# Four graph layers on eight cores: layer norm's 1/std applied after the products, leaky ReLU in place in PSUM, orders and banks laid out anew

## The chip, the cores and the metric

The kernel runs on the 8 cores of one Trainium2 chip. Each core computes 8 of the 64 graphs, with no traffic between cores. The metric is the device time of the slowest core, in microseconds (us). The engines of a core are PE (TensorE, matmuls), DVE (VectorE), ACT (ScalarE), POOL (GpSimd) and SP (SyncE, which issues the loads and stores).

## The reference, cut to what matters

Every graph has 128 nodes with 256 features. Four layers follow one another, each with a residual:

```python
h = jnp.maximum(_layernorm(x, axis=-1), 0.0)          # (x - m) / sqrt(v + eps), then relu
x = x + _L0_gnn_ref(adj, h, ...)   # 4 heads: xl = h@W1; e = leaky_relu(asrc + adst, 0.2); masked softmax over axis 1
                                   # out = attn @ xl + b1, elu, then the same with one head and W2 ("B" in the kernel)
h = ...; x = x + _L1_gnn_ref(h, ...)   # "C": scores (hW+b) attn (hW+b)^T, masked softmax, elu
h = ...; x = x + _L2_gnn_ref(h, ...)   # "D": leaky 0.2 of e_src + e_dst, softmax, only the 16 largest kept, elu
h = ...; x = x + _L3_gnn_ref(h, ...)   # "E": leaky 0.1, softmax, elu
```

1/std is one positive number per node, and relu(s*y) = s*relu(y) for s > 0, so it may be applied to the rows of h, or to the rows of h@W.

## The kernel before, in words

Everything of a core stays on the chip: weights and graphs are loaded once (15 loads issued by SP, two small ones by ACT), and each graph goes through its steps alone. The order is written out by hand, as one list of calls per engine at the end of each engine's block; each engine runs its list strictly in order. A step waits for the semaphores of the steps that it needs, and a step of PE that writes a PSUM bank also waits, by its argument `after`, for the last reader of what lay in that bank. The table `BANK` says which of the 8 banks each step of each graph uses. Numbers in the lists are graphs, 0 to 7; x arrives in four loads of two graphs each (`x_in0` to `x_in3`), the last of them for graphs 6 and 7.

Layer norm of layer k and graph u: `statistics` (L1377), `mean_and_variance` (L1382), `variance_and_eps` (L1387) and `negative_mean` (L1392) on DVE; `reciprocal_std` (L351, var to the power -0.5) and `normalise` (L358, (x - mean) * rstd) on POOL; `turn_norm` (L605; `turn_norm_whole`, L593, for layer 1) transposes on PE; `relu_copy` (L985) on ACT takes the relu while it rounds the high half of h out of PSUM; `low_h` (L1438) on DVE makes the low half. A product with a weight (`features_times`) is three passes over high and low halves (L507).

Attention: `scores0` and `scores` put mask plus one score vector into a PSUM bank z. `scaled0` and `scaled` (L993, L1020) on ACT write relu(4z' + ...) of it to SBUF, one instruction a head; `leaky_and_maximum` (L1413) on DVE combines this with z from PSUM into the negated leaky ReLU in SBUF, and gives the row's extreme in the same instruction, one for each head; `exponentials0` and `exponentials` (L1001, L1028) on ACT read this from SBUF, write the exponentials there, and sum them. `turn_weights` transposes the weights, `copy_weights` copies them out, `attend` multiplies them with the values.

Further steps named below: `bias_values0` (L1294) adds the bias to the products of layer 0 as DVE takes them out of PSUM; `copy_values` (L1040) on ACT takes out the products of D and E; `add_residual` (L386, POOL) and `elu_sum` (L1521, DVE) end layers C, D and E; `attention_weights` (L365), `low_hid` (L377), `low_h1` (L371) and `weights_low` (L342) are POOL's other wide steps; `high_hid` (L1452) and `high_h1` (L1444) are casts on DVE, `keep_top` is L1512, and `columns` (L1306) are dot products of weights with attention vectors, of two SBUF inputs, which need the load `rows_in`.

Of the kernel before, what the change touches and what calls it, by code (L numbers as in the profile page):

```python
# [8 lines left out]
F32 = mybir.dt.float32  # L21
# [3 lines left out]
ALU = mybir.AluOpType  # L25
# [31 lines left out]

BANK = {
# [10 lines left out]
}  # L69

# [14 lines left out]


def graph_layers(nc, x, adj, w1, w1t, cols1, b1, w2, rows, wl, wlt, bl, alt, w3, w4, out):
    with ExitStack() as ctx:
# [38 lines left out]

# [6 lines left out]

# [11 lines left out]

# [14 lines left out]

# [8 lines left out]
        nmean = each("nmean", [G])  # L170
# [15 lines left out]

# [19 lines left out]

# [45 lines left out]
        def rise(slope):  # L252

            return (1 - slope) / slope

# [22 lines left out]
        def _(sp):  # L278
# [6 lines left out]

# [16 lines left out]
            for u in range(GRAPHS):  # L302
                p, g = where(u)
                sp.wait_ge(*done("tE", u))
                sp.dma_start(out[u], res[4][:, p, g, :]).then_inc(sem("stored"), 16)
            sp.wait_ge(sem("stored"), 16 * GRAPHS)

        @block.gpsimd
        def _(pool):
# [13 lines left out]

# [21 lines left out]

# [7 lines left out]

            def normalise(k, u):
                p, g = where(u)
# [24 lines left out]


# [12 lines left out]
            normalise(0, 0)  # L394
            normalise(0, 1)
            reciprocal_std(0, 2)
            reciprocal_std(0, 3)
            normalise(0, 2)
            normalise(0, 3)
            reciprocal_std(0, 4)  # L400
            reciprocal_std(0, 5)
            normalise(0, 4)
            normalise(0, 5)
            attention_weights(0)
            reciprocal_std(0, 6)
            normalise(0, 6)
            reciprocal_std(0, 7)
            attention_weights(1)
            weights_low(2)
            attention_weights(2)  # L410
            low_hid(0)
            normalise(0, 7)
            attention_weights(3)
            low_hid(1)
            attention_weights(4)
            attention_weights(5)
            weights_low(3)
            weights_low(4)
            low_hid(2)
            low_hid(3)  # L420
            low_hid(4)
            reciprocal_std(1, 0)
            attention_weights(6)
            low_hid(5)
            normalise(1, 0)
            attention_weights(7)
            reciprocal_std(1, 1)
            normalise(1, 1)
            low_hid(6)
            low_h1(0)  # L430
            reciprocal_std(1, 2)
            low_hid(7)
            normalise(1, 2)
            reciprocal_std(1, 3)
            reciprocal_std(1, 4)
            normalise(1, 3)
            normalise(1, 4)
            reciprocal_std(1, 5)
            normalise(1, 5)
            low_h1(1)  # L440
            low_h1(2)
            reciprocal_std(1, 6)
            add_residual("C", 0)
            normalise(1, 6)
            add_residual("C", 1)
            reciprocal_std(2, 0)
            normalise(2, 0)
            reciprocal_std(1, 7)
            normalise(1, 7)
            reciprocal_std(2, 1)  # L450
            normalise(2, 1)
            add_residual("C", 2)
            low_h1(3)
            add_residual("C", 3)
            reciprocal_std(2, 2)
            add_residual("C", 4)
            normalise(2, 2)
            add_residual("C", 5)
            reciprocal_std(2, 3)
            reciprocal_std(2, 4)  # L460
            normalise(2, 3)
            normalise(2, 4)
            add_residual("D", 0)
            reciprocal_std(2, 5)
            normalise(2, 5)
            add_residual("C", 6)
            reciprocal_std(3, 0)
            add_residual("C", 7)
            normalise(3, 0)
            reciprocal_std(2, 6)  # L470
            add_residual("D", 1)
            normalise(2, 6)
            reciprocal_std(2, 7)
            reciprocal_std(3, 1)
            normalise(2, 7)
            normalise(3, 1)
            add_residual("D", 2)
            add_residual("D", 3)
            reciprocal_std(3, 2)
            add_residual("D", 4)  # L480
            normalise(3, 2)
            add_residual("D", 5)
            reciprocal_std(3, 3)
            reciprocal_std(3, 4)
            normalise(3, 3)
            add_residual("D", 6)
            reciprocal_std(3, 5)
            normalise(3, 4)
            normalise(3, 5)
            add_residual("E", 0)  # L490
            reciprocal_std(3, 6)
            add_residual("D", 7)
            normalise(3, 6)
            add_residual("E", 1)
            reciprocal_std(3, 7)
            normalise(3, 7)
# [1431 lines left out]
```

## Time and profile before

| | us |
|---|---|
| runs: median of 3 | 140.1 |
| runs: lowest, highest | 139.55, 141.63 |
| profiled execution, slowest core (its own time as the profile gives it, from first to last instruction) | 138.4 |
| profiled execution, fastest core | 135.3 |
| busy: PE, PE weight loads | 119.6, 106.4 |
| busy: DVE, ACT, POOL | 107.7, 97.5, 85.8 |

The profile is of one execution, on its slowest core. Busy times are unions of the instructions' spans; neighbouring instructions of one engine overlap in the record, so a short instruction's duration is longer than the distance from its start to the start of the next one. That distance is called the pitch below. The profile states no time around the span; the runs' median is 1.7 us above it.

### The profile page before, as it was taken

The page shows a single profiled execution, that of the slowest core. Times are in us where ns is not written, and L with a number is a line of the kernel's source. Part 1 is how long each engine was busy: PE and PEld are TensorE (multiplying, and loading weights), DVE is VectorE, ACT ScalarE, POOL GpSimd, SP SyncE. Part 2 cuts the span into 40 slices and gives each one's busy share as a digit, 9 for nine tenths or more (in the row PEclk, how much of TensorE's full clock was granted, in tenths as well). Part 3 has the DMA queues.
Part 4 walks back from the last instruction along what each step waited for, and adds up shares of the span by engine and source line. Part 5 has one row for each costly group of instructions (what it writes and reads, how often), then busy time and mean ns, then how long its engine had stood idle before and what let it go on. Part 6 is the DMA issues. An engine that isn't in the chain of part 4 may idle for free.

```text
span 138.4 us, 3018 instructions; the slowest of 8 cores (135.3 to 138.4 us)
## 1 busy us (share of the span) xinstructions
PE 119.6 (86%) x829; PEld 106.4 (77%) x829; DVE 107.7 (78%) x491; ACT 97.5 (70%) x342; POOL 85.8 (62%) x120
## 2 busy tenths in 40 slices
PE   6949999649999799999999999988988897897940
PEld 5639989529999687999999999988968673595620
DVE  1358479198899998996888759598999999987342
ACT  3032148635899849889916865777898899999990
POOL 3504207083780568898499597659876649995270
PEclk9985699986999999999999999999999999999996
DMA  3999887100000000000000000000000000011113
GB/s 85 209 319 255 245 314 214 32 2 0 2 0 5 2 0 0 0 7 0 0 0 5 0 2 7 0 0 0 0 0 5 2 0 2 0 38 43 38 62 127
DMA packets 6815, 7.00 MB, mean 51 GB/s; under 512 B 784, under 2 KB 6416, under 8 KB 6672
## 3 DMA queue, kind: packets, MB, share of 16 engines
q1 hardware_dynamic: 6384, 6.82, 17.0%
q8 instruction: 7, 0.11, 0.3%
q10 hardware_dynamic: 416, 0.01, 0.2%
q14 instruction: 8, 0.07, 0.1%
HBM read 5.77 MB, written 1.05 MB: 49 GB/s over the span
## 4 chain that ended last, share of the span: by engine, by line
PE 33%; DVE 21%; POOL 13%; SPq 10%; DMA 9%; ACT 6%; issue 5%; ACTq 1%; DVEq 0%; POOLq 0%
PE ps L507 26%; DMA res<-in_x 9%; SPq L283 8%; POOL res L386 6%; DVE scratch L1306 5%; POOL norm L358 4%; POOL rstd L351 3%; DVE work L1413 2%; ACT work L1055 2%; DVE res L1521 2%; DVE work L1294 2%; PE ps L693 1%; DVE split L1438 1%; PE ps L605 1%; PE ps L593 1%
## 5 line engine op out<-in xcount | busy, mean ns | idle before, releaser
L507 PE MATMUL ps<-w_s,split 128*128 128x258 f32 (+1 forms) x288 | 43.6, 301 | 1.0 <-DVE split L1438 0.5
L507 PEld LDWEIGHTS ps<-w_s,split 128*128 128x128 f32 x288 | 38.4, 198 | 2.6 <-issue 2.2
L351 POOL TENSOR_TENSOR rstd<-vare,minus_half 128x1 f32<-128x1 f32 x32 | 19.6, 620 | 18.6 <-DVE vare L1387 18.4
L386 POOL TENSOR_TENSOR res<-res,work 128x256 f32<-128x256 f32 x24 | 17.8, 744 | 9.4 <-ACT work L1055 9.3
L358 POOL TENSOR_SCALAR norm<-res,nmean,rstd 128x256 f32<-128x256 f32 x32 | 19.4, 611 | 0.8
L507 PE MATMUL ps<-val,work 128*128 128x256 f32 x64 | 19.4, 394 | 0.6 <-DVE val L1294 0.4
L1377 DVE BATCH_NORM_STATS2 stats<-res 128x6 f32<-128x256 f32 x32 | 12.9, 416 | 5.9 <-DMA res<-in_x 5.7
L365 POOL TENSOR_TENSOR work<-work,rden 128x512 f32<-128x512 f32 x8 | 8.4, 1052 | 13.3 <-DVE rden L1425 13.3
L1521 DVE SCALAR_TENSOR_TENSOR res<-work,res 128x256 f32<-128x256 f32 x24 | 11.9, 506 | 4.4 <-POOL res L386 3.2
L1413 DVE CUSTOM_DVE_ANT_0 work<-ps,work 128x128 f32<-128x128 f32 x56 | 13.7, 281 | 1.9 <-ACT work L1020 1.3
L1001 ACT ACTIVATE work<-work,nmax 128x128 f32<-128x128 f32 x32 | 12.4, 395 | 1.5 <-DVE nmax L1413 1.4
L377 POOL TENSOR_TENSOR split<-work,split 128x512 fp32r<-128x512 f32 x8 | 10.5, 1318 | 3.8 <-DVE split L1452 3.8
L1055 ACT ACTIVATE work<-ps,rden 128x256 f32<-128x256 f32 x24 | 11.3, 483 | 0.6 <-PE ps L507 0.4
L1438 DVE SCALAR_TENSOR_TENSOR split<-ps,split 128x256 fp32r<-128x256 f32 x24 | 9.8, 412 | 2.3 <-ACT split L985 2.2
L507 PEld LDWEIGHTS ps<-val,work 128*128 128x128 f32 x64 | 9.8, 190 | 2.0 <-issue 1.5
L1062 ACT ACTIVATE work<-ps,rden 128x256 f32<-128x256 f32 x24 | 11.2, 489 | 0.0
L605 PE MATMUL ps<-ident,norm 128*128 128x128 f32 x48 | 9.4, 293 | 2.0 <-POOL norm L358 1.7
L1028 ACT ACTIVATE work<-work,nmax 128x128 f32<-128x128 f32 x24 | 9.6, 402 | 1.6 <-DVE nmax L1413 1.6
L993 ACT ACTIVATE work<-ps,work 128x128 f32<-128x128 f32 x32 | 8.8, 384 | 2.5 <-PE ps L632 2.5
L693 PE MATMUL ps<-ident,work 128*128 128x128 f32 x32 | 8.5, 282 | 2.1 <-DVE work L1512 1.1
L985 ACT ACTIVATE split<-ps 128x256 fp32r<-128x256 f32 x24 | 9.1, 386 | 1.3 <-PE ps L605 1.3
L1306 DVE CUSTOM_DVE_ANT_0 scratch<-w_in,rows_s 128x256 f32<-128x256 f32 x16 | 9.7, 651 | 0.0
(98 smaller groups left out, 286.1 us busy)
## 6 DMA issues: line engine op xcount, KB each, us to landing
res<-in_x SPq DMA_DIRECT2D x4, 256.0 KB, 8.5
w_in<-in_w SPq DMA_DIRECT2D x2, 512.0 KB, 9.0
rows_s<-in_rows SPq DMA_DIRECT2D x1, 1024.0 KB, 12.7
out<-res SPq DMA_DIRECT2D x8, 128.0 KB, 1.8
w1t_in<-in_w1t SPq DMA_DIRECT2D x1, 512.0 KB, 7.2
adj_s<-in_adj SPq DMA_DIRECT2D x1, 512.0 KB, 8.6
w_in<-in_w SPq DMA_DIRECT2D x2, 256.0 KB, 12.6
b_s<-in_b SPq DMA_DIRECT2D x1, 256.0 KB, 11.4
```

The costliest lines, as they stand in the source:

```text
L351: nc.gpsimd.tensor_tensor(rstd[:, p, g:g + 1], vare[:, p, g:g + 1], minus_half[:, :], ALU.pow)\
L358: nc.gpsimd.tensor_scalar(norm[:, p, g, :], res[k][:, p, g, :], nmean[:, p, g:g + 1], rstd[:, p, g:g + 1], ALU.add, ALU.mult).then_inc(sem ...
L386: nc.gpsimd.tensor_tensor(res[k + 1][:, p, g, :], res[k][:, p, g, :], pos(p, g), ALU.add)\
L507: return nc.tensor.matmul(out_, lhsT, rhs, start=start, stop=stop)
L1001: ins = nc.scalar.activation(attn0(g, p)[:, h, :], attn0(g, p)[:, h, :], ACT.Exp, scale=-1.0, bias=nmax0[:, p, g, h:h + 1], accum_out=den0 ...
L1055: nc.scalar.activation(pos(p, g), bank(f"o{X}", u)[:, 0:DIM], ACT.Relu, scale=rden[:, p, g:g + 1])\
L1062: nc.scalar.activation(elu(p, g), bank(f"o{X}", u)[:, 0:DIM], ACT.Exp, scale=rden[:, p, g:g + 1])\
L1306: return nc.vector.tensor_tensor_reduce(scratch, w, v, factor, 0.0, ALU.mult, ALU.add, into)\
L1377: nc.vector.bn_stats(stats[:, p, g, :], res[k][:, p, g, :]).then_inc(sem(f"stat{k}"), 1)
L1413: return nc.vector.tensor_tensor_reduce(out_, z, out_, -slope, LARGEST, ALU.add, ALU.min, largest)
L1438: nc.vector.scalar_tensor_tensor(out=hT[:, p, LOW, :, mine], in0=chunks(bank(f"tr{k}", u)[:, 0:DIM]), scalar=0.0, in1=hT[:, p, HIGH, :, mi ...
L1521: nc.vector.scalar_tensor_tensor(out=new, in0=elu(p, g), scalar=1.0, in1=new, op0=ALU.min, op1=ALU.add)\
```

## The change

It alters five things.

1. `normalise` goes from POOL to DVE. For layers 0, 2 and 3 it is max(x - mean, 0), which needs no 1/std; for layer 1 it is (x - mean) * rstd and waits for `reciprocal_std`. `negative_mean` goes.
2. 1/std of layer 0 is applied in `bias_values0`, of layers 2 and 3 in `copy_values`; both now wait for `reciprocal_std`, which stays on POOL.
3. `relu_copy` is a plain copy, and `low_h` a plain subtraction.
4. `scaled0` and `scaled` are a Prelu that reads z from PSUM and writes it back in place. The maximum is a reduce over z in PSUM, one for all four heads in layer 0; the exponentials read z from PSUM. Bank z is so held until the exponentials are done: `after` names `ex`, `exB`, `exD`, `exE` where it named `mx`, `mxB`, `mxD`, `mxE`.
5. The lists of all four engines and the table `BANK` are laid out anew. The 15 loads keep their order, and the stores too.

```diff
-            def normalise(k, u):                                   # POOL
-                pool.wait_ge(*done(f"pow{k}", u))
-                pool.wait_ge(*done(f"nm{k}", u))
-                nc.gpsimd.tensor_scalar(norm[:, p, g, :], res[k][:, p, g, :], nmean[:, p, g:g + 1],
-                                        rstd[:, p, g:g + 1], ALU.add, ALU.mult).then_inc(sem(f"norm{k}"), 1)
-            def negative_mean(k, u):                               # DVE
-                nc.vector.tensor_scalar(nmean[:, p, g:g + 1], mv[:, p, g, 0:1], -1.0, None, ALU.mult)...
+            def normalise(k, u):                                   # DVE
+                dve.wait_ge(*done(f"aggr{k}", u))
+                if k == 1:
+                    dve.wait_ge(*done("pow1", u))
+                    nc.vector.tensor_scalar(norm[:, p, g, :], res[k][:, p, g, :], mv[:, p, g, 0:1], rstd[:, p, g:g + 1],
+                                            ALU.subtract, ALU.mult).then_inc(sem("norm1"), 1)
+                else:
+                    nc.vector.tensor_scalar(norm[:, p, g, :], res[k][:, p, g, :], mv[:, p, g, 0:1], 0.0,
+                                            ALU.subtract, ALU.max).then_inc(sem(f"norm{k}"), 1)
...
-                    ins = nc.scalar.activation(attn0(g, p)[:, h, :], cols(bank("z", u), h), ACT.Relu,
-                                               scale=rise(SLOPE_L0), bias=score(val0(g, p), 1, h))
+                    ins = nc.scalar.activation(cols(bank("z", u), h), cols(bank("z", u), h), ACT.Prelu,
+                                               bias=score(val0(g, p), 1, h), alpha=SLOPE_L0)
...
-                    ins = nc.scalar.activation(attn0(g, p)[:, h, :], attn0(g, p)[:, h, :], ACT.Exp, scale=-1.0,
+                    ins = nc.scalar.activation(attn0(g, p)[:, h, :], cols(bank("z", u), h), ACT.Exp,
...
             def copy_values(X, u):
                 act.wait_ge(*done(f"w{X}", u))
-                nc.scalar.activation(val[:, p, g, :], bank(f"w{X}", u)[:, 0:DIM + 2], ACT.Copy)...
+                act.wait_ge(*done(f"pow{LAYER[X]}", u))
+                nc.scalar.activation(val[:, p, g, :], bank(f"w{X}", u)[:, 0:DIM + 2], ACT.Identity,
+                                     scale=rstd[:, p, g:g + 1]).then_inc(sem(f"wc{X}"), 1)
...
-                tt(val0(g, p)[:, half, :], bank(name, u)[:, 0:HALF], b1_s[:, half, :], ALU.add)...
+                dve.wait_ge(*done("pow0", u))
+                nc.vector.scalar_tensor_tensor(out=val0(g, p)[:, half, :], in0=bank(name, u)[:, 0:HALF], scalar=rstd[:, p, g:g + 1],
+                                               in1=b1_s[:, half, :], op0=ALU.mult, op1=ALU.add)...
...
             def maximum0(u):
-                for h in range(HEADS):
-                    ins = leaky_and_maximum(attn0(g, p)[:, h, :], cols(bank("z", u), h), SLOPE_L0, nmax0[:, p, g, h:h + 1])
+                nc.vector.tensor_reduce(nmax0[:, p, g, :], bank("z", u).rearrange("p (h n) -> p h n", h=HEADS), AX.X, ALU.max,
+                                        negate=True).then_inc(sem("mx"), 1)
...
             def maximum(X, u):
-                leaky_and_maximum(prob(p, g), bank(f"z{X}", u)[:, 0:NODES], SLOPE[X], nmax[:, p, g:g + 1])\
+                nc.vector.tensor_reduce(nmax[:, p, g:g + 1], bank(f"z{X}", u)[:, 0:NODES], AX.X, ALU.max, negate=True)\
```

Two places of DVE's new list matter below. Around the last load of x, the old list has `maximum0(1)`, `statistics(0, 6)`, `statistics(0, 7)`, `mean_and_variance(0, 6)`, `reciprocal0(0)`. The new list has ahead of `statistics(0, 6)` also `reciprocal0(0)`, `(1)`, `(2)`, `bias_values0(0, 2)`, `(0, 3)`, `(1, 3)`, `maximum0(2)`, `low_h(0, 4)` and `columns(2, 0)`, and PE's new list turns and attends graphs 0, 1 and 2 (`turn_weights0`, `attend0`) before it touches graph 6. For layer 1 the new list has `variance_and_eps(1, 6)` with `normalise(1, 6)` straight behind it.

POOL's new list is the old one without its 32 `normalise`, with a few steps exchanged.

## Rows read from the trace of the kernel before

**Rows 1.** The page: the chain that ended last, by engine.

```profile
PE 33%; DVE 21%; POOL 13%; SPq 10%; DMA 9%; ACT 6%; issue 5%; ACTq 1%; DVEq 0%; POOLq 0%
```

**Rows 2.** Windows by stage: window, length, busy (count) PE PEld DVE ACT POOL, PEclk, DMA, GB/s.

```profile
14.54:27.25 12.71, 11.81 (x79) 10.94 (x78) 7.75 (x38) 7.65 (x29) 2.65 (x5) 0.93 0.66 208
27.25:53.00 25.75, 21.70 (x165) 20.12 (x166) 24.37 (x106) 18.65 (x66) 15.00 (x14) 0.93 0.01 2
53.00:88.00 35.00, 34.93 (x283) 33.33 (x282) 28.85 (x127) 25.70 (x93) 28.26 (x35) 1.00 0.01 2
88.00:114.28 26.28, 23.91 (x173) 20.93 (x172) 24.59 (x122) 22.58 (x82) 18.38 (x28) 1.00 0.00 1
114.28:126.39 12.11, 9.77 (x62) 7.14 (x61) 11.46 (x54) 11.29 (x41) 11.47 (x19) 1.00 0.06 21
126.39:138.40 12.01, 6.13 (x33) 4.24 (x33) 4.45 (x16) 8.28 (x31) 4.29 (x6) 0.89 0.20 68
```

**Rows 3.** Timeline at the last load of x: start, us, engine, line, idle before.

```profile
27.25 0.75 DVE L1377 BATCH_NORM_STATS2 stats<-res 128x6 f32<-128x256 f32 x2 [3.19 <-DMA res<-in_x]
28.00 0.14 DVE L1425 RECIPROCAL rden<-den 128x4 f32<-128x4 f32 x1
28.23 1.04 POOL L365 TENSOR_TENSOR work<-work,rden 128x512 f32<-128x512 f32 x1 [4.89 <-DVE rden L1425]
29.42 0.63 PE L641 MATMUL ps<-ident,work 128*128 128x128 f32 x4 [3.06 <-POOL work L365]
```

**Rows 4.** Groups by line and form: busy us, mean ns, idle before.

```profile
L1413 DVE CUSTOM_DVE_ANT_0 work<-ps,work 128x128 f32<-128x128 f32 x56 | 13.7, 281 | 1.9 <-ACT work L1020 1.3 <-ACT work L993 0.4
L1476 DVE TENSOR_REDUCE nmax<-ps 128x1 f32<-128x128 f32 x8 | 2.2, 281 | 0.4 <-PE ps L507 0.3
L358 POOL TENSOR_SCALAR norm<-res,nmean,rstd 128x256 f32<-128x256 f32 x32 | 19.4, 611 | 0.8
L1452 DVE CAST split<-work 128x512 fp32r<-128x512 f32 x8 | 4.7, 600 | 0.0
L1028 ACT ACTIVATE work<-work,nmax 128x128 f32<-128x128 f32 x24 | 9.6, 402 | 1.6 <-DVE nmax L1413 1.6
L1028 ACT ACTIVATE work<-ps,nmax 128x128 f32<-128x128 f32 x8 | 2.9, 367 | 2.4 <-DVE nmax L1476 2.3
L1040 ACT ACTIVATE val<-ps 128x258 f32<-128x258 f32 x16 | 6.3, 395 | 1.1 <-PE ps L507 1.1
L1055 ACT ACTIVATE work<-ps,rden 128x256 f32<-128x256 f32 x24 | 11.3, 483 | 0.6 <-PE ps L507 0.4
L947 ACT ACT_TABLE_LOAD x1 | 1.3, 1283 | 1.7 <-PEq L1919 1.7
```

**Rows 5.** Timeline of DVE: pitches of a 128-wide, a 512-wide and a 1-wide step.

```profile
43.46 0.28 DVE L1413 CUSTOM_DVE_ANT_0 work<-ps,work 128x128 f32<-128x128 f32 x1
43.67 0.68 DVE L1431 SCALAR_TENSOR_TENSOR work<-work,ps 128x512 f32<-128x512 f32 x1
44.27 0.41 DVE L1358 SCALAR_TENSOR_TENSOR b_s<-rows_s,ps 128x256 f32<-128x256 f32 x1
4.75 0.22 DVE L1392 TENSOR_SCALAR nmean<-mv 128x1 f32<-128x1 f32 x2
```

**Rows 6.** DVE beside wide POOL steps: one meeting, then a line's min/median/max ns.

```profile
89.19 1.27 POOL L371 TENSOR_TENSOR split<-hT_whole,split 128x512 fp32r<-128x512 f32 x1
89.26 1.48 DVE L1521 SCALAR_TENSOR_TENSOR res<-work,res 128x256 f32<-128x256 f32 x1 [0.75 <-POOL res L386]
L1452 DVE CAST split<-work x8: 410/422/1176, 38.0 to 70.3; 128x512 fp32r<-128x512 f32 x8
```

**Rows 7.** POOL's `normalise` alone: stretch, length, busy (count), PEclk, DMA, GB/s.

```profile
114.28:126.39 12.11, 3.54 (x6) 1.00 0.06 21
```

**Rows 8.** Timeline: the layer norm of the last graph.

```profile
124.71 0.14 DVE L1387 TENSOR_SCALAR vare<-mv 128x1 f32<-128x1 f32 x1
125.69 0.55 POOL L358 TENSOR_SCALAR norm<-res,nmean,rstd 128x256 f32<-128x256 f32 x1
```

More of the change, by code:

```diff
@@ L1559, in _ @@
             mean_and_variance(0, 4)
-            low_h(0, 3)
+            maximum0(0)
+            normalise(0, 4)
+            maximum0(1)
+            variance_and_eps(0, 4)
             mean_and_variance(0, 5)
-            variance_and_eps(0, 4)
             copy_t1()
             variance_and_eps(0, 5)
-            wv_low()
-            negative_mean(0, 4)
-            negative_mean(0, 5)
-            maximum0(0)
-            bias_values0(1, 2)
+            maximum0(2)
+            normalise(0, 5)
@@ L1570, in _ @@
+            bias_values0(0, 3)
+            reciprocal0(0)
+            low_h(0, 4)
+            bias_values0(1, 3)
             copy_c()
-            maximum0(1)
+            reciprocal0(1)
+            reciprocal0(2)
+            columns(2, 0)
             statistics(0, 6)
             statistics(0, 7)
+            columns(2, 1)
+            maximum0(3)
+            low_h(0, 5)
+            bias_values0(0, 4)
+            bias_values0(1, 4)
             mean_and_variance(0, 6)
-            reciprocal0(0)
+            mean_and_variance(0, 7)
@@ L1592, in _ @@
-            bias_values0(0, 4)
-            bias_values0(0, 5)
-            reciprocal0(2)
-            low_h(0, 6)
-            high_hid(0)
-            negative_mean(0, 7)
-            m_low()
-            columns(3, 0)
-            maximum0(3)
-            maximum0(4)
-            maximum0(5)
-            elu0(1)
+            normalise(0, 6)
+            high_hid(0)
+            high_hid(1)
+            reciprocal0(3)
+            bias_values0(0, 5)
+            elu0(2)
+            low_h(0, 6)
@@ L1614, in _ @@
+            normalise(0, 7)
+            m_low()
+            bias_values_b(0)
+            maximum0(5)
+            low_h(0, 7)
+            elu0(3)
+            maximum0(6)
+            bias_values_b(1)
+            reciprocal0(5)
             bias_values0(0, 7)
-            columns(4, 1)
-            reciprocal0(5)
+            high_hid(3)
+            reciprocal0(6)
             maximum("B", 0)
-            bias_values0(1, 7)
-            bias_values_b(1)
-            reciprocal("B", 0)
-            elu0(2)
@@ L1716, in _ @@
[L1716 to L1726 removed]
+            low_h(2, 1)
+            bias_values_c(5)
+            reciprocal("C", 5)
+            normalise(1, 7)
+            elu_sum("C", 2)
@@ L1751, in _ @@
+            normalise(2, 4)
             variance_and_eps(2, 4)
-            low_h(2, 2)
+            first_eight(0)
+            reciprocal("D", 0)
+            reciprocal("D", 1)
+            without_eight(0)
+            first_eight(1)
+            next_eight(0)
+            without_eight(1)
+            keep_top(0)
+            next_eight(1)
             elu_sum("C", 5)
+            keep_top(1)
+            maximum("D", 2)
+            statistics(2, 5)
             negative_maximum_c(6)
-            statistics(2, 5)
@@ L1756, in _ @@
-            maximum("D", 1)
+            low_h(2, 4)
+            first_eight(2)
+            reciprocal("D", 2)
+            without_eight(2)
+            negative_maximum_c(7)
+            next_eight(2)
+            maximum("D", 3)
+            bias_values_c(6)
             reciprocal("C", 6)
-            negative_maximum_c(7)
+            reciprocal("C", 7)
+            keep_top(2)
+            reciprocal("D", 3)
+            first_eight(3)
             mean_and_variance(2, 5)
-            negative_mean(2, 5)
@@ L1796, in _ @@
             statistics(3, 1)
-            without_eight(3)
+            variance_and_eps(2, 7)
+            first_eight(4)
+            normalise(2, 7)
+            without_eight(4)
             low_h(2, 6)
-            next_eight(3)
+            next_eight(4)
+            reciprocal("D", 4)
+            keep_top(4)
+            maximum("D", 5)
+            low_h(2, 7)
             mean_and_variance(3, 1)
-            variance_and_eps(2, 7)
-            reciprocal("D", 3)
+            elu_sum("D", 2)
@@ L1869, in _ @@
-            statistics(3, 7)
-            reciprocal("E", 2)
-            mean_and_variance(3, 7)
-            negative_mean(3, 7)
-            variance_and_eps(3, 7)
+            statistics(3, 7)
+            reciprocal("E", 3)
+            mean_and_variance(3, 7)
+            normalise(3, 7)
+            variance_and_eps(3, 7)
+            low_h(3, 5)
+            low_h(3, 6)
             elu_sum("E", 1)
-            maximum("E", 3)
+            low_h(3, 7)
             maximum("E", 4)
-            low_h(3, 6)
```

1160 lines of the change are left out of this document (545 added, 615 removed), and 32 rows, old and new, of the table BANK.

## The prediction, made before the changed kernel ran

> **What bounds the kernel now.** I read the windows by stage first, then the chain of waits, then the groups and the timeline where the two disagree with a simple story. A kernel of this kind can tell about 2% from no change: below 137.3 us is faster, above 142.9 us slower, against the median of 140.1. The windows [rows 2] show five regimes after the loads begin. Up to 27.25 us the last load of x sets the pace. From 27.25 to 53 DVE is busy for 24.37 of 25.75 us and leads. From 53 to 88 PE is busy for 34.93 of 35.00: nothing that the other engines save there can be seen. From 88 to 126.39 no engine is alone: DVE is busy for 24.59 + 11.46 = 36.05 of 38.39 us, and in the last 12.11 of it POOL for 11.47 and ACT for 11.29. From 126.39 on the last graphs drain with nobody full. The chain by engine [rows 1] agrees: PE 33%, DVE 21%, and POOL 13%, although POOL is the least busy of the four; it is on the chain because layer norm goes DVE, POOL, POOL, PE for every graph. So a change pays if it takes DVE work out of 27 to 53 and 88 to 126, starts PE earlier, or shortens the drain. The sum is made against the profiled span of 138.4 us; the median is 1.7 above it, and I add 1.7 at the end.
>
> **Part 1, the order at the last load.** DVE waits 3.19 us for x of graphs 6 and 7, with the reciprocal of graph 0 (28.00), and through it POOL's weights (28.23) and PE's transposes (29.42), queued behind; PE so stands idle for 3.06 us [rows 3]. In the new list the reciprocals of graphs 0, 1 and 2 and six more DVE steps come ahead of that wait, and PE's list has the transposes and products of graphs 0 to 2 before graph 6. At the pitches of rows 5 (0.60 for 512 columns, 0.21 for 128, so 0.33 for 256 between them) the nine moved steps are 3 x 0.08 + 3 x 0.33 + 0.60 + 0.33 + 4 x 0.33 = 3.5 us, enough to fill 3.19. The `columns` step among them waits for another late load, `rows_in`; if that came last it would be the same stall under another name, so the bounds are 0 and -3.2. I take **-3.0**, as the reciprocal itself no longer stands behind either load. SP and the loads are as before; the two loads of ACT too.
>
> **Part 2, what DVE gains and loses.** Removed: 32 `negative_mean`, each a pitch of 0.22 - 0.14 = 0.08 [rows 5], 2.6 us. The eight four-fold maxima of layer 0, at 4 x 0.21 = 0.84, become one reduce of 512 columns out of PSUM, at 0.60 by the 512-wide step [rows 5]: -0.24 x 8 = 1.9 us. The 24 single ones become a reduce of 128, which takes 281 ns as the old step does [rows 4]: nothing. Added: 32 `normalise` of 256 columns, SBUF to SBUF, one input. The nearest row is the cast, 422 ns for 512 columns [rows 6], so 256 columns take about what a 128-wide step takes, a pitch of 0.21; if it ran at the other rate it would be 0.33. 32 x 0.21 = 6.7 (bound 10.6). `low_h` and `bias_values0` change form, not width: 0 (bounds -0.5 and +1). Net so far 6.7 - 2.6 - 1.9 = +2.2.
>
> Then there is POOL beside it. A DVE step with wide SBUF operands that meets a wide POOL step waits for its end: the sum at 89.26 takes 1.48 us where POOL's step began at 89.19 and took 1.27, and casts go from 422 ns to 1176 [rows 6]. The Trainium skill, page "SBUF — State Buffer", section "SBUF: two separate sides", states it as an exclusive lock on a port pair that GpSimd shares with such VectorE instructions, whole instruction against whole instruction. By that rule the change carries 32 steps from the one side of the lock to the other, and puts DVE, which leads, on the losing side. The trace agrees as far as these rows go. The mean cast loses 600 - 422 = 0.18 us [rows 4, 6]. POOL gives up 19.4 us of wide steps [rows 4], so I take 0.11 for each `normalise`, +3.5, and give 2.5 back for the wide DVE steps that are left and meet POOL less (about 56 of them, losing 0.15, a third of it saved). DVE's total is +3.2; its bounds, with delays of 0 and of the full 0.75, are about -0.3 and +25.
>
> Of DVE's time the share that leads is (24.4 + 36.1) of a total near 108 [rows 2], 56%: **+1.8** on the path. The rest lies under PE's 35 us. The new stall, `normalise(1, 6)` straight behind its variance, with elements of POOL's power between (0.55 to 1.0 us each), lies there too; uncovered, three such stalls would cost 2 us.
>
> **Part 3, what POOL gives back.** In 114.28 to 126.39 POOL's `normalise` is 3.54 us [rows 7] of a stretch that POOL fills. DVE has 0.65 idle there and 1.69 in the stretch before it [rows 2], 2.3 together: once POOL is out of the way DVE ends it. I take half, **-1.2** (bounds 0 and -2.3).
>
> **Part 4, the last graph.** From its variance at 124.71 to the end of its norm at 126.24 [rows 8] are 1.5 us, which become one DVE step of about 0.25: **-1.3**. 1/std is then needed only after the product.
>
> **Part 5, ACT.** The exponentials now read PSUM: 367 against 402 ns [rows 4], 56 of them, -2.0. `copy_values` gets a per-row scale, as the take-out with `rden` has: 483 against 395 [rows 4], 16 of them, +1.4. Prelu written back to PSUM is shown nowhere; between 0.03 less and 0.03 more each, +-1.7 for 56. ACT is full only in the stretch before the drain. **0** (bounds +-1.5). In all: 138.4 - 3.0 + 1.8 - 1.2 - 1.3 = 134.7, and 136.4 with the 1.7.
>
> **The rivals.**
> - *More than I count.* The new lists are free of 32 POOL steps, so DVE's idle 2.3 us vanish, its delays come out near 0 (Part 2 ends at -0.2 on the path) and the start gives all 3.2: 138.4 - 3.2 - 0.2 - 2.3 - 1.3 = 131.4, 133.1 with the 1.7. For it: DVE meets 30% less of POOL's wide steps. Against: POOL is busy for 28 of PE's 35 us anyway.
> - *The gain is swallowed.* `columns` waits for `rows_in` as DVE did for x (Part 1 gives 0), and Part 3 gives nothing as DVE is full: 138.4 + 1.8 - 1.3 = 138.9, 140.6 by the median. For it: DVE has only 6% idle from 88 on.
> - *Slower: POOL delays the new DVE steps.* Place: 88 to 126, where DVE leads. Price: at the full 0.75 a step, 32 steps are 24 us, less 2.5, plus 2.2, of which 56% is +13.3; with the gains of 5.5 that is +7.8, 147.9. It decides from the point where DVE adds 8.3 on the path (2.8 beyond the gains), a mean delay of 0.47 a step. Midway, at 0.6, it gives 145. Against: the mean cast shows 0.18. This is also where the page's rule, read as "every such step meets POOL", would put the time.
> - *Banks.* z is held through the exponentials, four of which follow each other at about 0.39 in layer 0, 1.6 us more for each graph. If PE waits for that once in each of the four layers of the fullest stage, 4 x 1.0 are lost of its 35 us: 140.4. Against: it has eight banks, and steps that wait carry other steps' names.
> - *Tables.* One table load serves Relu, Copy, Identity and Exp now [rows 4]. If Prelu needed another, some 28 runs of Prelu would cost two loads of 1.28 each, 72 us: 208.
>
> **How the numbers follow.** Forecast 0.46, at 136.4 (own range 133.8 to 138.8, faster in 0.33, same in 0.13); more than counted 0.19, all faster; swallowed 0.18, all same; slower by POOL 0.11, of it 0.10 slower, 0.01 same; banks 0.04, of it 0.01 slower; tables 0.02, slower. Faster 0.33 + 0.19 = 0.52; slower 0.10 + 0.01 + 0.02 = 0.13, and I move 0.02 from same to slower as lists written anew can miss in ways that no row shows: same 0.33, slower 0.15. The range leaves out the slow cases and the best twentieth: 131.0 to 141.8.
>
> **What would show it.** PE without its idle 3.06 us near 27, and the first layer-0 transposes of weights at 24 to 26 us; POOL's share of busy down by some 19 us and from 13% of the chain to under 5%; `normalise` on DVE at about 0.28 us undisturbed, its mean under 0.45 us; DVE's busy total at 108 to 112; the 512-wide reduce at 0.68; one table load. Wrong: a mean `normalise` above 0.7 us, a stall at `columns`, idle PE between the end of a product and an `after` on `ex`, or DVE idle in 88 to 126 as much as before.

## The result: 146.2 us, slower by 3.5%

The kernel after takes 146.16 us (median of 4 runs, 144.21 to 147.27) and the kernel before 140.67 in the same comparison: the ratio is 1.035, its 95% interval 1.027 to 1.042. The forecast was 136.4 us, its range ended at 141.8, so it missed by 10 us and on the wrong side.

The slowest of eight cores jumps by a few us from run to run. Where I compare kernels or stages below I therefore also use the mean of the eight cores' spans ("mean span"): 142.0 us after against 136.3 to 136.6 before, +5.5. Ratios, their intervals and mean spans are of runs in the faster of the chip's two states, the medians are of all runs, and of the columns of the table below only old_both_bank's is from a slow execution.

The page of after, busy time and the chain that ended last:

```profile
PE 120.2 (84%) x829; PEld 106.0 (74%) x829; DVE 114.2 (80%) x411; ACT 97.9 (69%) x342; POOL 66.8 (47%) x88
...
DVE 42%; PE 25%; ACT 12%; issue 10%; DMA 7%; POOL 2%; SPq 1%; DVEq 1%; ACTq 0%
```

POOL gave up 19.0 us and left the chain (13% in [rows 1]), as foreseen. DVE, with 80 instructions fewer, is busy for 6.5 us more and doubles its share of the chain. What POOL gave up did not shorten the whole; what the new load of DVE cost, the experiments below separate.

Two of the windows of [rows 2], now for after (columns as there, core 7):

```profile
53.00:88.00 35.00, 32.50 (x254) 30.23 (x253) 27.71 (x86) 20.79 (x73) 18.73 (x20) 1.00 0.01 2
114.28:126.39 12.11, 10.24 (x68) 7.83 (x67) 12.11 (x60) 11.62 (x44) 6.02 (x10) 1.00 0.04 13
```

The line to read is 53 to 88: PE ran 254 matmuls there and 283 before, and is no longer full (32.50 of 35.00). This is the stretch under which the prediction hid 44% of DVE's new work.

Counting matmuls shows where the time goes better than busy shares. Both kernels issue 829; the table gives the moment at which TensorE had issued a share of them, averaged over the eight cores of one profiled execution, and for the other kernels, which the experiments introduce, the difference to before (minus is ahead):

| share | before, us | after | new_late | old_norm | old_norm_thin | old_leaky_bank | old_both_bank | old_late2 |
|---|---|---|---|---|---|---|---|---|
| 20% | 35.2 | -1.6 | -2.4 | -0.5 | -0.1 | +0.2 | +1.1 | -1.0 |
| 30% | 46.3 | -1.3 | -2.1 | -0.2 | +0.1 | +2.1 | +3.2 | -2.3 |
| 35% | 52.1 | +2.0 | -3.1 | -0.2 | +0.1 | +1.2 | +2.3 | -2.7 |
| 45% | 62.1 | +2.6 | -1.9 | +0.9 | +1.1 | +1.2 | +2.9 | -2.9 |
| 70% | 88.0 | +6.4 | +4.7 | +1.6 | +1.1 | +1.5 | +3.6 | -1.8 |
| 85% | 106.9 | +6.7 | +5.1 | +2.2 | +1.0 | +1.5 | +4.2 | -1.4 |
| 100% | 131.5 | +5.5 | +4.0 | +3.4 | +0.9 | +1.2 | +4.9 | -1.5 |

After leads by 1.6 us at 35, falls 3.3 back between 46 and 52, and 3.8 more between 62 and 88. (The new lists issue the matmuls in another order, so equal counts are not exactly equal work; with each matmul counted by its usual length the last figure is 3.5.) The first loss is mainly one hole. VectorE's timeline of after (start, duration):

```profile
42.42 0.41 DVE L1261 CUSTOM_DVE_ANT_0 scratch<-w_in,rows_s 128x256 f32<-128x256 f32 x1
42.77 1.48 DVE L1261 CUSTOM_DVE_ANT_0 scratch<-w_in,rows_s 128x256 f32<-128x256 f32 x1
...
45.28 1.25 DVE L1261 CUSTOM_DVE_ANT_0 scratch<-w_in,rows_s 128x256 f32<-128x256 f32 x1
46.46 1.48 DVE L1261 CUSTOM_DVE_ANT_0 scratch<-w_in,rows_s 128x256 f32<-128x256 f32 x1
...
48.22 0.34 DVE L1352 TENSOR_SCALAR norm<-res,mv 128x256 f32<-128x256 f32 x1
```

and POOL's and TensorE's beside it:

```profile
41.23 2.73 POOL L367 TENSOR_TENSOR split<-work,split 128x512 fp32r<-128x512 f32 x2
45.12 1.13 POOL L355 TENSOR_TENSOR work<-work,rden 128x512 f32<-128x512 f32 x1 [1.15 <-DVE rden L1383]
46.21 1.45 POOL L340 TENSOR_TENSOR w_s<-w_in,w_s 128x516 fp32r<-128x516 f32 x1
...
48.71 0.65 PE L558 MATMUL ps<-ident,norm 128*128 128x128 f32 x2 [2.81 <-DVE norm L1352]
```

The eight dot products of `columns` for layers D and E stand in a row, and `normalise` of graph 7 behind them. Three take 1.25 to 1.48 us, the others 0.39 to 0.42. Each stretched one overlaps a wide POOL step and ends within 0.3 us of its end, as in [rows 6]. TensorE has nothing else in its list and idles for 2.81 us. In 42 to 52 us it was busy for 7.17 to 7.21 us on every core of after and for 8.52 to 8.73 before, and on seven of the eight cores of after its granted clock was at half speed (1.2 GHz instead of 2.4) for 3.4 us, beginning within 1.5 us after the idle.

### The profile page after: what moved, and what is told of

The parts are those of the page before. It is cut to its first block, busy times and chain, and to the rows that moved or that the text cites. A ratio compares the mean times of both kernels' runs of the same rounds, so it can differ in the third digit from the quotient of the medians.

```text
span 142.5 us, 2913 instructions; the slowest of 8 cores (141.4 to 142.5 us)
## 1 busy us (share of the span) xinstructions
PE 120.2 (84%) x829; PEld 106.0 (74%) x829; DVE 114.2 (80%) x411; ACT 97.9 (69%) x342; POOL 66.8 (47%) x88
## 3 DMA queue, kind: packets, MB, share of 16 engines
HBM read 5.77 MB, written 1.05 MB: 48 GB/s over the span
## 4 chain that ended last, share of the span: by engine, by line
DVE 42%; PE 25%; ACT 12%; issue 10%; DMA 7%; POOL 2%; SPq 1%; DVEq 1%; ACTq 0%
PE ps L463 20%; DMA w1t_in<-in_w1t 7%; DVE res L1477 5%; DVE stats L1331 4%; DVE scratch L1261 4%; DVE norm L1352 3%; DVE split L1252 3%; ACT work L954 3%; ACT ps L946 2%; DVE work L1389 2%; DVE nmax L1426 2%; DVE split L1408 2%; PE ps L558 2%; DVE res L1444 2%; DVE work L1456 2%
## 5 line engine op out<-in xcount | busy, mean ns | idle before, releaser
L463 PE MATMUL ps<-w_s,split 128*128 128x258 f32 (+1 forms) x288 | 44.5, 302 | 0.6 <-DVE split L1252 0.4
L463 PEld LDWEIGHTS ps<-w_s,split 128*128 128x128 f32 x288 | 39.0, 200 | 2.6 <-DVE split L1252 1.7
L348 POOL TENSOR_TENSOR rstd<-vare,minus_half 128x1 f32<-128x1 f32 x32 | 18.7, 595 | 39.6 <-DVE vare L1341 39.6
L982 ACT ACTIVATE work<-ps,nmax 128x128 f32<-128x128 f32 x32 | 11.8, 372 | 6.7 <-DVE nmax L1432 3.7
L1477 DVE SCALAR_TENSOR_TENSOR res<-work,res 128x256 f32<-128x256 f32 x24 | 12.4, 522 | 3.6 <-POOL res L374 1.8
L946 ACT ACTIVATE ps<-ps,work 128x128 f32<-128x128 f32 x32 | 8.7, 354 | 5.9 <-PE ps L585 5.9
L954 ACT ACTIVATE work<-ps,nmax 128x128 f32<-128x128 f32 x32 | 11.5, 424 | 1.0 <-DVE nmax L1377 1.0
L558 PEld LDWEIGHTS ps<-ident,norm 128*128 128x128 f32 x48 | 5.9, 153 | 8.0 <-issue 7.6
L1252 DVE TENSOR_TENSOR split<-ps,split 128x256 fp32r<-128x256 f32 x24 | 9.7, 411 | 1.3 <-ACT split L938 1.1
L988 ACT ACTIVATE work<-ps 128x128 f32<-128x128 f32 x32 | 8.6, 290 | 2.2 <-PE ps L646 2.1
```

Source lines behind the costliest of these rows:

```text
L348: nc.gpsimd.tensor_tensor(rstd[:, p, g:g + 1], vare[:, p, g:g + 1], minus_half[:, :], ALU.pow)\
L463: return nc.tensor.matmul(out_, lhsT, rhs, start=start, stop=stop)
L558: ins = nc.tensor.transpose(cols(bank(f"tr{k}", u), c, P), norm[:, p, g, c * P:(c + 1) * P], ident[:, :])
L946: ins = nc.scalar.activation(cols(bank("z", u), h), cols(bank("z", u), h), ACT.Prelu, bias=score(val0(g, p), 1, h), alpha=SLOPE_L0)
L954: ins = nc.scalar.activation(attn0(g, p)[:, h, :], cols(bank("z", u), h), ACT.Exp, bias=nmax0[:, p, g, h:h + 1], accum_out=den0[:, p, g, h ...
L982: nc.scalar.activation(prob(p, g), z, ACT.Exp, bias=nmax[:, p, g:g + 1], accum_out=den[:, p, g:g + 1])\
```

## The experiments

Kernels called old_ are the kernel before with one edit, new_ the kernel after with one edit. Ratios are to the kernel before in the same comparison, with the 95% interval.

**The change in halves, in the old lists.** old_leaky puts the leaky ReLU in place with one maximum over four heads:

```diff
- relu(...) -> SBUF ; leaky_and_maximum x4 ; exp(-SBUF)
+ Prelu z -> z (PSUM) ; tensor_reduce max x1 ; exp(z)      # and after=("mx*", u) -> ("ex*", u)
```

> The kernel before with the leaky ReLU alone changed: Prelu in place in PSUM, one reduce over four heads, exponentials from PSUM, every wait on a maximum for a bank turned into a wait on the exponentials; lists and banks as before, except that ACT takes the exponentials of E, graph 0, ahead of the take-out of D, graph 7. Theory 1 (the new lists and banks lose the time): the new operations are neutral or a little good, 138.5 to 141.5. Theory 2 (the operations load DVE and hold the banks): DVE saves some 2 us of work here, so faster by 0 to 2 us unless PE waits for the banks; if the held banks are what costs, 143 or more with PE idle before steps whose wait names an exponential.

143.50 us, 1.025 (1.021 to 1.030). TensorE had no stall of this size at that place before; now the waits of old_leaky in 110 to 118 us (engine, line, what it waited for: total, times, longest) say

```profile
PE ps L507 <- ACT work L1029: 2.1, 1, 2.1
```

`values("D", 7)` takes the bank that the scores of graph 0 in layer E now hold until their exponentials. So I handed five banks on in another order:

```diff
- values("D",7, after=("exE",0)) ; values("E",1, after=("eD",2)) ; attend("D",5, after=("lo2",7)) ...
+ values("D",7, after=("eD",2)) ; values("E",1, after=("lo2",7)) ; ... turn_weights("E",0, after=("exE",0))
```

> The kernel before with the leaky ReLU in place in PSUM as in the run old_leaky, but with five PSUM banks around the values of graph 7 in layer D handed on in another order, so that TensorE doesn't wait there for the exponentials of graph 0 in layer E, and ScalarE's list stays as it was. If old_leaky's 3.4 us came from that one place: 139.5 to 140.8. Rival, holding the bank of the scores through the exponentials costs at many places, or the maximum and the exponentials themselves are dearer: 142.5 to 143.5 as before.

141.73 us, 1.017 (1.008 to 1.026). The mean span is 1.7 us over before's, where old_leaky's is 3.5 over it: about half of the loss was the order of these five banks, together with ScalarE's order at that place, which is again that of before. The rest is lost in layer 0 (+1.2 in the table by 52 us, next to nothing after), where z is held through four exponentials and TensorE waits for them. Its waits in 25 to 56 us, for `exponentials0`, 2.8 us on every core, which before doesn't have:

```profile
PE ps L530 <- ACT work L1024: 2.8, 3, 1.2
```

VectorE's saving (105.6 us busy against 107.7) is not seen in the time.

old_norm puts 1/std behind the products and `normalise` on VectorE:

```diff
- POOL: (x + nmean) * rstd          DVE: negative_mean
+ DVE: max(x - mean, 0), layer 1: (x - mean) * rstd ; rstd as scale of the take-outs
```

> The kernel before with the layer norm alone changed: subtraction and relu on DVE where the negated mean was made, 1/std behind the products; layer 1's step stands a few DVE steps behind its variance; lists and banks as before otherwise. Theory 1 (lists and banks): 137 to 141, as the norm leaves POOL and the chain from DVE to PE gets shorter. Theory 2 (DVE cannot take 32 more steps): DVE busy rises by 6 to 8 us and the time by 3 to 5, to 143 to 145.

143.99 us, 1.031 (1.024 to 1.038). VectorE's busy total is 114.5 us against 107.7, the mean span 4.2 us longer.

> Both changes of the operations (layer norm's 1/std behind the products with the normalise on VectorE, and leaky ReLU in place with one maximum over four heads) in the lists of the kernel before, with the five banks around the values of graph 7 in layer D handed on in another order. old_norm cost 4.2 us in the mean span of the eight cores and old_leaky_bank 1.7. If the two add up, 145 to 147 us, and then the new lists and banks as a whole are worth nothing or a little beside them; rival: they overlap, 143.5 to 144.5, and the new lists themselves cost 1.5 us or more.

That is both edits together: 145.0 us, 1.033 (1.028 to 1.038), mean span +4.8. So the operations alone, in lists not made for them, cost within 1 us of the whole change, and the intervals of the two ratios overlap: neither a gain nor a loss of the new order is seen in the sum.

**Load or place?** Two runs cut `normalise` to 2 columns:

```diff
- tensor_scalar(norm[:, p, g, :], res[k][:, p, g, :], ...)
+ tensor_scalar(norm[:, p, g, 0:2], res[k][:, p, g, 0:2], ...)     # the rest set to 0.7 once
```

> The changed kernel with its 32 normalise steps on VectorE cut from 256 columns to 2 (the other columns of the tile are set to 0.7 once while the first loads are under way, so that part of the computation is left out). Lists and banks stay as they are. Load theory: those steps take 14.5 us of VectorE (24 of mean 375 ns and 8 of mean 724 ns), and over half of it leads; cut to some 70 ns each they leave 12 us fewer, so 139 to 142 us against about 145.5. Rival, the lists and banks as written anew are what costs: the steps stand where they stood and wait as before, so under 1.5 us comes back, 144 to 146.

145.09 us, 1.036 (1.027 to 1.044), so by the metric no faster than after (1.035); the mean span is 1.4 us shorter than after's. The expectation held an error: a step of 2 columns is not 70 ns. Groups by tile of the thin kernel, then of after (min/median/max ns):

```profile
L1353 DVE TENSOR_SCALAR norm<-res,mv x24: 203/219/740, 5.1 to 130.0; 128x2 f32<-128x2 f32 x24
L1350 DVE TENSOR_SCALAR norm<-res,mv,rstd x8: 269/288/1244, 64.6 to 94.5; 128x2 f32<-128x2 f32 x8
```

```profile
L1352 DVE TENSOR_SCALAR norm<-res,mv x24: 333/345/711, 4.7 to 129.2; 128x256 f32<-128x256 f32 x24
L1349 DVE TENSOR_SCALAR norm<-res,mv,rstd x8: 396/413/1380, 63.4 to 94.0; 128x256 f32<-128x256 f32 x8
```

Two thirds of a step's duration stay, and even a 2-column one is stretched to 1.2 us. In the mean over the cores the 32 steps occupy VectorE for 8.6 us instead of 12.5. But the dots, `high_hid` and `keep_top` became 1.4 us longer together, so without the 1.8 us in which the edit sets the other columns once, at the start, VectorE's whole fell by 2.2 us and not by 4. In the old lists:

> The run old_norm (lists of before, normalise on VectorE, 1/std behind the products) with its 32 normalise cut from 256 columns to 2, the other columns set once to 0.7, so that this part of the computation is left out. Load theory: old_norm's 3.9 us are VectorE's 12 us more of work and the delays in it, and 2.5 us or more come back (140 to 141.5). Rival, the steps cost by their place (VectorE waits in order for what they need, and the steps behind them wait too): under 1 us comes back, 143 to 144.

141.73 us, 1.010 (1.006 to 1.015): the median is 2.3 us under old_norm's, the mean span 2.0, for 3.7 us taken from VectorE's whole. So the load is a cause in both lists, and at about the same rate: 1.4 us of mean span for 2.2 in the new ones, 2.0 for 3.7 in the old. What stays against before, 4.1 us of mean span in the new lists and 2.3 in the old, is not the width of these steps; in the old lists it arises from 57 us on (+1.1 in the table by 62).

**POOL's wide steps.** Residual sums and low halves cut to 2 columns, `attention_weights` left:

> The changed kernel with POOL's wide steps cut to 2 columns (24 residual sums of mean 762 ns, 8 low halves of 512 columns of mean 1335 ns, 4 of layer 1 of mean 1396 ns; the numbers that they should give are left out; the eight products with the attention weights stay). Delay theory (VectorE steps wait for the end of a wide POOL step, 12.6 us of such delay in all in the trace of after): most of the delay goes, some 56% of it on the path, so 138 to 141 us, the mean of the normalise of layers 0, 2 and 3 falls from 375 to about 330 ns and the stretched dot products from 1.3-1.5 us to 0.41. Rival, the plain load of VectorE and not the delay: under 2 us comes back (143.5 to 146), although the stretched steps are short again.

> Control for new_thin_pool: the kernel before with the same steps of POOL cut to 2 columns (24 residual sums, 8 low halves of 512 columns, 4 of layer 1; their numbers are left out), its 32 normalise of 256 columns stay on POOL. new_thin_pool came out 7.4 us under the kernel after. If it is the change that made the kernel sensitive to POOL's wide steps (more VectorE steps that meet them), this one gains clearly less, 2 to 4.5 us (135.5 to 138). Rival: both kernels lose as much to them, and the delay is no cause of the difference: 6 us or more, 132 to 134.

New 138.74 us and old 134.72 (ratio 0.960, 0.953 to 0.966). In mean spans after gains 7.5 us, before 5.3, which lies between what the two theories had foreseen. Both kernels pay for POOL's wide steps (for meetings as well as for the waits for POOL's results, which this edit doesn't separate); the change makes it 2.2 us dearer. 3.2 us of difference stay without them. The mean `normalise` of layer 1 fell from 724 to 488 ns.

**The hole.** new_early7 moves `normalise(0, 7)` up behind `normalise(0, 6)`:

> The changed kernel with one DVE step moved: the norm of layer 0, graph 7, straight behind that of graph 6, ahead of the eight dot products of the weights of D and E. Theory 1 (lists): the hole of 3.0 us in PE at 46 to 49 us goes, and the half clock after it; 142.5 to 144.5. Theory 2 (DVE load): DVE has as much to do as before, PE's hole only moves, 145.5 to 147.

144.49 us, 1.034 (1.028 to 1.039), with after's ratio within its interval, and a mean span 0.5 us shorter than after's: TensorE then waits 1.9 us for the next thing behind the dots, `m_low`. Then the dots themselves were moved:

```diff
- columns(3,0) columns(3,1) ... columns(4,0) columns(4,1)           # at 42 us
+ columns(3,*) behind reciprocal("B",4), columns(4,*) behind reciprocal("C",1) and variance_and_eps(1,6)
```

> The changed kernel with the eight dot products for the score columns of layers D and E moved from 42 to 48 us, where VectorE is full and normalise of graph 7 stands behind them, to VectorE's idle stretches at 70 and 81 us; the rounding of those weights on ScalarE and POOL's low halves move with them. List theory: TensorE's one wait of 3 us for that normalise goes, and half of the eight dots' 6 us reaches the end: 141 to 143.5 us. Rival: VectorE was as full with other work, and what comes back at 48 us is lost again by 88: 144.5 to 146.

145.22 us, 1.033 (1.025 to 1.041), the mean span 1.4 us shorter than after's. The hole is closed: 5.1 us ahead of after at 52 us in the table, of which 1.7 are left at 88. It loses 6.6 us between 62 and 88, after 3.8. The difference is mostly my placing: TensorE is idle for 4.3 us in that stretch, 2.1 in after, and 1.6 of them are one wait for a bias step behind the moved dots. The same moves in the old lists:

> The kernel before with the same eight dot products moved from 38 to 50 us to VectorE's idle stretches at 71 to 81 us, with the rounding and the low halves of those weights. If VectorE's work in 27 to 53 us sets the end, as the prediction had it: 1.5 to 3 us less, 137 to 138.5. Rival: the lists of before fit their own timing so closely that a moved step costs elsewhere what it gives there, as in old_start: 139.5 to 142.

140.4 us, 1.000 (0.996 to 1.004). It was 3.6 us ahead at 57 us and gave 3 back by 88, of it 1.6 to 2.0 us on every core in three or four waits of TensorE for `bias_values_b`, which stands behind moved dots. One of them, VectorE of old_late, core 1 (start, duration):

```profile
65.11 1.50 DVE L1306 CUSTOM_DVE_ANT_0 scratch<-w_in,rows_s 128x256 f32<-128x256 f32 x1
...
66.55 0.41 DVE L1294 TENSOR_TENSOR val<-ps,b_s 128x258 f32<-128x258 f32 x1
```

and TensorE behind it:

```profile
67.11 0.29 PE L680 MATMUL ps<-ident,val 128*128 128x128 f32 x1 [0.98 <-DVE val L1294]
```

> As old_late, but seven of the eight dot products of 0.41 us put one by one into VectorE's idle stretches of 0.6 to 1.5 us between 62 and 89 us of the kernel before, none of them ahead of a bias_values_b step. old_late was 3.6 us ahead of before at 57 to 67 us and gave 3 back by 83, in three waits of TensorE for bias_values_b behind the dots. If those waits are the reason: 2 to 3 us less than before, 137 to 138.5. Rival, the stage is full and gives the lead back in any case: 139.5 to 140.5.

139.31 us, 0.989 (0.977 to 1.0005), mean span 0.7 us shorter: at best 1%, and the interval just reaches no change. It keeps 1.5 of a lead of 2.9 in the table. That is the best version that I have.

**Part 1 alone.** reciprocal, one bias step and two low halves ahead of the last statistics:

> The kernel before with Part 1 alone and smaller: reciprocal of graph 0, one bias step and the two low halves of graphs 4 and 5 stand ahead of the statistics of graphs 6 and 7 in VectorE's list; nothing else is changed. If the start is worth what it saves (the span of every core of before follows the landing of its last x), 1.5 to 2.5 us less: 137.6 to 138.6. Rival: what is saved at 27 us is swallowed by VectorE, which is full up to 53 us, and the time stays at 139.8 to 140.5.

143.09 us, 1.024 (1.017 to 1.031): the low halves wait for TensorE, which waits for the weights behind the reciprocal. The statistics came 3.4 us later, and the whole rest of the kernel, to the last `elu_sum`, 1.6 to 1.8 us later. Without the low halves, on top of old_late2:

> old_late2 with Part 1 done so that VectorE waits for nothing but x: the reciprocal of graph 0 and two bias steps whose products are there stand ahead of the statistics of graphs 6 and 7 (old_start had two low halves in that place, which wait for TensorE). If the start is worth something once the later stage doesn't swallow it: 1 to 2 us under old_late2, 137 to 138.5, and faster than both kernels. Rival: the lead is given back between 62 and 126 us and the time is old_late2's, 139 to 140.5.

141.33 us, 1.009 (1.003 to 1.014), so again slower than without it: `statistics(0, 6)` begins at 28.1 us in the mean over the cores, 25.5 in old_late2. VectorE (core 1) waits for TensorE instead of x:

```profile
29.15 0.77 DVE L1294 TENSOR_TENSOR work<-ps,b_s 128x260 f32<-128x260 f32 x2 [0.96 <-PE ps L507]
```

**`normalise` on POOL after all.** Three runs put it back there, written as on VectorE: new_poolnorm (all layers), old_fold_pool (old lists, where it stood) and new_pool1 (layer 1 alone).

> The changed kernel with the normalising step given back to POOL, in front of its 1/std (behind it in layer 1), all else as changed. Theory 1 (lists and banks): still 144 to 147, or slower, as each norm takes 0.55 us on POOL instead of 0.35 on DVE. Theory 2 (DVE is overloaded): DVE busy falls from 114 to about 102 us and the time to 140 to 142.

> The kernel before with 1/std behind the products, but with the subtraction of the mean left on POOL, ahead of the power (layers 0, 2, 3) or behind it (layer 1); the 32 negative_mean steps of VectorE go. This is the fold alone without the 32 wide steps on VectorE. If it is those steps on VectorE that cost: no slower than before, 138 to 140.5, as VectorE loses 2.6 us of work and gains about 1 in bias_values0. Rival, the fold itself costs (the take-outs wait for the power, and are dearer): 142 to 144.

> The changed kernel with the normalise of layer 1 alone (8 steps, the ones that still need 1/std first) put back on POOL, each straight behind its reciprocal_std; lists otherwise as they are. Hop theory: in after TensorE falls from 2.6 to 6.4 us behind the kernel before between 62 and 88 us (mean of eight cores) because VectorE, in order, waits for POOL's power ahead of each of these steps and meets POOL's wide steps in them (1.33 and 1.38 us instead of 0.41); without them 1.5 to 3 us come back: 142.5 to 144.5. Rival: the order of the other steps in that stage costs it: 145 to 146.5.

169.67 us (1.213), 147.29 us (1.045, 1.036 to 1.054) and 148.78 us (1.061, 1.052 to 1.069). All three were spoilt by a thing I hadn't thought of. POOL's groups of old_fold_pool:

```profile
L363 POOL TENSOR_SCALAR norm<-res,mv 128x256 f32<-128x256 f32 x24 | 28.7, 1202 | 17.5 <-DVE mv L1389 17.4
```

The same width with add and mult takes 611 ns in [rows 4] (there the mean also comes from a tile of its own). Written with the negative mean and add:

> As new_pool1, but POOL's normalise of layer 1 in the form of the kernel before (add the negative mean, then multiply; 560 ns there), because subtract and multiply took POOL 1257 ns for the same 256 columns in old_fold_pool; 8 negative_mean steps of VectorE come back. If new_pool1 was slow by that form alone, 3 to 4 us of its loss go: 144.5 to 146 us. If the wait for the power ahead of the steps on VectorE is what costs between 62 and 88 us, another 1.5 to 3: 142 to 144. Rival, POOL's places in the new list don't suit it: 147 or more.

145.11 us, 1.037 (1.030 to 1.045): the form was 3.7 us of new_pool1. Against after (1.035) nothing is won by the metric. That doesn't clear VectorE's wait for POOL's power, as one wait was exchanged for another. In the stretch of 62 to 88 us (from 45% to 70% of the matmuls) TensorE is idle for 2.1 us on every core of after, for at most 0.3 in before. The longest such wait of after (core 7):

```profile
78.59 1.29 POOL L361 TENSOR_TENSOR split<-hT_whole,split 128x512 fp32r<-128x512 f32 x1
78.70 1.33 DVE L1349 TENSOR_SCALAR norm<-res,mv,rstd 128x256 f32<-128x256 f32 x1 [0.19 <-POOL rstd L348]
...
80.02 0.27 DVE L1432 TENSOR_REDUCE nmax<-ps 128x1 f32<-128x128 f32 x1
80.33 0.37 ACT L982 ACTIVATE work<-ps,nmax 128x128 f32<-128x128 f32 x1 [1.67 <-DVE nmax L1432]
...
80.84 0.70 PE L463 MATMUL ps<-val,work 128*128 128x256 f32 x2 [0.92 <-ACT work L982]
```

`normalise(1, 5)` waits for POOL's power, then meets POOL's `low_h1` and takes 1.33 us where an undisturbed one takes 0.41. The maximum of graph 1 in layer C is queued behind it, the exponentials wait for the maximum, and TensorE for them. On this core VectorE waits 1.95 us in all for the power ahead of four of these eight steps, and three of the eight take 1.05 to 1.38 us. In new_pool1b these waits of TensorE are gone, and in their place it waits 2.0 us for `low_h1`, `low_hid`, `attention_weights` and the norm on POOL.

## Why the prediction was wrong, by its own steps

**Part 1, -3.0: failed, and at its first step.** The reciprocals of graphs 1 to 4 ended 3.0 to 6.3 us earlier in the mean over the cores, but that of graph 0 only 0.2, and TensorE began to transpose layer 0's weights at 29.1 us in the mean, 29.0 before, not at 24 to 26. And the 3.19 us of [rows 3] are a wait of one core. In before VectorE waited for x of graphs 6 and 7 on three cores (0.58, 1.57 and 3.19 us); on cores 1 and 3 it ran into the load without a wait, here core 1,

```profile
28.25 0.75 DVE L1377 BATCH_NORM_STATS2 stats<-res 128x6 f32<-128x256 f32 x2
```

and both still ended at 138.2 us, 0.2 short of the slowest. A metric that takes the slowest core can't gain 3 us from one core's wait. After led by 1.6 us of TensorE's work at 35 us; by 52 us it was gone. The steps moved ahead also put off `statistics(0, 6)`, from 26.6 us in the mean over the cores to 32.1. In before every core ends 110.0 to 111.2 us behind the start of this step, in after 109.3 to 110.4, so a core that is late here is late at its end. That putting it off is a cause isn't shown: old_both_bank has it at 26.3 us and is about as slow as after.

**Part 2, +1.8: the term that was mis-sized most.** `normalise` has a pitch of 0.30 us in layers 0, 2 and 3 and 0.66 in layer 1 (means over all cores), 24 x 0.30 + 8 x 0.66 = 12.5 us against 32 x (0.21 + 0.11) = 10.2; I had taken 0.21 from the cast's rate for a step whose undisturbed pitch is 0.26 (0.32 in layer 1). `bias_values0` takes 477 ns against 418 (+0.9), where I had 0. The other terms came near: the maxima gave 2.2 (1.9), and the 2.5 us given back for fewer meetings came too, with 1.3 of it in the casts and 1.0 in `keep_top`. VectorE's total is +6.5, where I had +3.2. (Its upper bound, given as +25, adds up to 23.7; nothing rests on it.) The share on the path, 56%, was of the right size: the two runs with thin `normalise` gave back 1.4 us for 2.2 and 2.0 for 3.7, and old_norm's 6.8 us more made 4.2, its waits included. What fell is the sentence that the rest, and the new stalls behind POOL's power with it, lie under PE's 35 us: TensorE idles for 2.1 us in that stretch of after, behind such steps. PE's full stretch lasts as long as every other engine delivers, and VectorE (28.85 of 35 busy) had little room. The rule of the page "SBUF — State Buffer", section "SBUF: two separate sides", in the Trainium skill pointed the right way, and the trace agrees with it for the dots of two SBUF inputs (1.25 to 1.48 us beside a POOL step, 0.41 without). But the mean delay of `normalise` was only (24 x 0.03 + 8 x 0.31) / 32 = 0.10 us (mean less median), not the 0.47 at which I let the slower rival decide.

**Part 3, -1.2: nothing.** POOL's 3.54 us in the last full stretch went ([rows 7]) and VectorE filled it: in the 12.11 us up to the end of the last norm it is busy for 12.04 on every core of after, for 10.9 to 11.5 in before.

**Part 4, -1.3: right in kind.** From the last aggregate to the end of the norm are 0.75 us, 1.64 before (means over cores), -0.9; the rest of the drain takes 0.4 longer, which leaves -0.5.

**Part 5, 0: wrong.** Prelu costs 354 to 360 ns, the reduce of 512 columns 680, there is one table load, copy_values 489: all as costed. What I costed at nothing beside it is the held bank, +3.4 us in the old lists and +1.9 with five banks handed on otherwise (medians). The rival *Banks* had this mechanism, at 0.3 us of sum above no change, in the wrong stage: the waits came in layer 0 (2.8 us in old_leaky_bank) and at D's graph 7 (2.1 in old_leaky).

**The rivals.** The time, 146.2, lies where *POOL delays the new DVE steps* ends (145 to 147.9), but its mechanism is only a part: the mean delay is under a quarter of its threshold. *Swallowed* was nearest in kind (the start gives nothing) and too cheap. The real case was two of the rivals at once, load and bank, plus a start whose lead was lost by 52 us. I had given each a chance alone and their sum none.

**Left open.** Of the 3.8 us that the new lists lose in 62 to 88 us, 2.1 are the waits of TensorE shown above; what the other 1.7 are stays open. It isn't the hole before (new_late), and the columns of `normalise` are 0.9 us of it (new_thin_norm). With POOL's wide steps cut the loss falls to 1.6, and TensorE's idle there to 0.6. The order of the new lists there was not tried against the old order with the same operations, as each kernel's waits for banks fit its own order only.

## What to carry to other kernels

Price a saving at the metric's core: look at the same wait on every core, and at what the cores without it end at. Work moved to an engine that is 80% busy was paid here at a half to two thirds although another engine looked full, and a matmul engine that is full in the profile is a result of the others' punctuality. An in-place step in PSUM costs the time that its bank is held longer, so find the next product for that bank first; and in lists written out by hand judge each half of a change in the old order before reading anything from the whole.

## What the runs showed of the hardware

- POOL's tensor_scalar of 256 columns takes 1.19 to 1.31 us (means of three runs) as subtract with max or mult, and 0.61 to 0.63 as add and mult with the mean from another tile (before and new_pool1b), for the same width.
- A VectorE step of 2 columns with a per-row operand takes 0.22 us and the next one starts 0.13 behind it; for one of 256 it is 0.35 and 0.26 (medians of new_thin_norm and after). Both are stretched beside POOL's wide steps, the narrow ones to as much as 1.24 us beside a POOL step of 1.28.
- After TensorE's idle of 2.8 us its clock was half for 3.4 us on seven cores and not on the eighth, core 1, whose span (141.5) is no better than core 2's (141.4).
